# A selective-scan network on one core: dlt summed by TensorE in a PSUM bank and copied out by ScalarE, in place of a VectorE operation

### What is the reference?

```python
dbc = jnp.einsum('bkcl,krc->bkrl', xs, x_proj_w)
dlt, b, c = (dbc[:, :, :R], dbc[:, :, R:R + N], dbc[:, :, R + N:])
dlt = jnp.einsum('bkrl,kdr->bkdl', dlt, dt_proj_w) + dt_proj_b[None, :, :, None]
dlt = jax.nn.softplus(dlt)
dA = dlt[..., None] * A_log[None, :, :, None, :]
phi = jnp.exp(-jnp.cumsum(dA, axis=3))
dbx = dlt[..., None] * jnp.swapaxes(b, 2, 3)[:, :, None] * xs[..., None]
h = phi * jnp.cumsum(dbx / (phi + 1e-12), axis=3)
y = jnp.einsum('bkdln,bknl->bkdl', h, c) + Ds[None, :, :, None]
```

### Which lines change?

From run 3 on, VectorE's operation for dlt is gone. ScalarE reads the C bank twice instead of once: Abs with the bias, to the place where the exponential is made, and Relu with the bias, which is the positive part. The signal `dt_sb`, which says that the C bank has been read, comes with the Relu. VectorE writes the logarithm term to SBUF (`TL`) and not back into the C bank. TensorE multiplies the positive part and the logarithm term by the identity and sums them in the C bank (four float32 matmuls, at the start of piece 3), and ScalarE copies the sum to `DL` between its third and its last block of decays. The cumulative sum keeps its place on VectorE; its lower bound, read from the C bank, is then dlt itself.

```diff
+SUMMED_FROM = 3
...
+        dlt_psum = sig("dlt_psum", RUNS - SUMMED_FROM)
...
-                    f(u(DL[r % 2], PC), two_banks(C_BANK), ACT.Identity, bias=one("dtb", 128, r // 3))\
-                        .then_inc(dt_sb.sem, 1)
+                    if r < SUMMED_FROM:
+                        f(u(DL[r % 2], PC), two_banks(C_BANK), ACT.Identity, bias=one("dtb", 128, r // 3))\
+                            .then_inc(dt_sb.sem, 1)
+                    else:
+                        act.wait_ge(cs_ready.sem, cs_ready.at(b, r))
+                        act.wait_ge(g_ready.sem, g_ready.at(b, (r - 1) * NSTATE))
+                        f(u(CS[r % 2], PC), two_banks(C_BANK), ACT.Abs, bias=one("dtb", 128, r // 3))\
+                            .then_inc(sp_abs.sem, 1)
+                        f(u(DL[r % 2], PC), two_banks(C_BANK), ACT.Relu, bias=one("dtb", 128, r // 3))\
+                            .then_inc(dt_sb.sem, 1)
+
+                def dlt_copied(r):
+                    act.wait_ge(dlt_psum.sem, dlt_psum.at(b, r + 1 - SUMMED_FROM))
+                    f(u(DL[r % 2], PC), two_banks(C_BANK), ACT.Copy).then_inc(dlt_ready.sem, 1)
...
-                        softplus_abs(r + 1)
+                        if r + 1 < SUMMED_FROM:
+                            softplus_abs(r + 1)
                     decays(1)
...
                     guards(1)
                     guards(2)
                     decays(2)
+                    if SUMMED_FROM <= r + 1 < RUNS:
+                        dlt_copied(r + 1)
                     decays(3)
                     guards(3)
...
+                def dlt_sum(r):
+
+                    pe.wait_ge(sp_log1p.sem, sp_log1p.at(b, r + 1))
+                    for c0, cw in PC_CUTS:
+                        for k, at in enumerate((DL[r % 2], TL)):
+                            last = mm(PS[:, C_BANK + c0 // 512, 0:cw], ident, u(at + c0, cw), start=(k == 0),
+                                      stop=(k == 1))
+                    last.then_inc(dlt_psum.sem, 1)
+
                 for t in range(PIECES):
                     r, n = divmod(t, NSTATE)
+                    if n == DLT_AT and SUMMED_FROM <= r + 1 < RUNS:
+                        dlt_sum(r + 1)
...
-                    v.scalar_tensor_tensor(out=log_at(r), in0=log_at(r), scalar=LOG_MARGIN, in1=u(TW, PC),
+                    v.scalar_tensor_tensor(out=u(TL, PC) if r >= SUMMED_FROM else log_at(r), in0=log_at(r),
+                                           scalar=LOG_MARGIN, in1=u(TW, PC),
                                            op0=ALU.add, op1=ALU.min).then_inc(sp_log1p.sem, 1)
...
-                        if r + 1 < RUNS and n == slot(r, FIRST_DLT_AT, DLT_AT):
+                        if r + 1 < SUMMED_FROM and n == slot(r, FIRST_DLT_AT, DLT_AT):
                             dlt(r + 1)
```

### What does the profiler show before the change?

One profiled execution on the slowest core, in us unless ns is written; L12 is line 12 of the kernel. 1 busy time (PEld: TensorE's weight loads), 2 busy tenths in 40 slices (PEclk: granted clock), 3 DMA queues, 4 the chain that ended last, 5 costly groups with the idle time before them and its releaser, 6 DMA issues.

```text
span 5236.0 us, 52273 instructions
## 1 busy us (share of the span) xinstructions
PE 3657.2 (70%) x12456; PEld 1760.9 (34%) x12456; DVE 4422.2 (84%) x3889; ACT 3582.2 (68%) x4576; POOL 3815.2 (73%) x2252
## 2 busy tenths in 40 slices
PE   7766666669786666666877666666688766666668
PEld 4422222224532222222453222222245322222224
DVE  4599999996559999999555999999955599999995
ACT  4488888872548888886245888878624588887862
POOL 2299999991329999999132999999813299999981
PEclk8899999999889999999988999999997899999999
DMA  0122222220013222221001222222100122222210
GB/s 26 30 87 74 77 76 76 76 70 9 8 30 87 79 76 76 75 78 65 9 8 38 86 77 75 79 73 79 61 15 2 41 83 79 73 79 73 80 59 7
DMA packets 121678, 307.58 MB, mean 59 GB/s; under 512 B 24644, under 2 KB 25412, under 8 KB 120356
## 3 DMA queue, kind: packets, MB, share of 16 engines
q1 hardware_dynamic: 120900, 300.40, 18.6%
q10 hardware_dynamic: 448, 3.54, 0.2%
HBM read 290.87 MB, written 5.90 MB: 57 GB/s over the span
## 4 chain that ended last, share of the span: by engine, by line
issue 31%; PE 24%; DVE 23%; ACT 16%; POOL 4%; DVEq 1%; ACTq 1%; DMA 0%; SPq 0%; POOLq 0%
PE psum L835 12%; DVE work L1367 11%; DVE psum L1353 7%; ACT work L722 5%; ACT work L708 4%; PE psum L1035 3%; POOL work L502 2%; PE psum L1080 2%; ACT L708 2%; PE psum L898 2%; PE psum L882 2%; PE psum L1008 1%; POOL work L517 1%; ACT small L720 1%; ACT work L638 1%
## 5 line engine op out<-in xcount | busy, mean ns | idle before, releaser
L502 POOL TENSOR_TENSOR work<-work 128x768 f32<-128x768 f32 x1152 | 2076.9, 1820 | 50.2 <-ACT work L722 50.2
L1035 PE MATMUL psum<-work,packed_weights 128*128 128x512 f32 (+1 forms) x4608 | 1787.8, 513 | 151.8 <-DVE work L1324 36.8
L1008 PE MATMUL psum<-b_c_split_rows,state_selectors 96*128 96x512 bf16 x3168 | 809.5, 341 | 1205.9 <-DVE work L1367 1127.4
L517 POOL TENSOR_TENSOR work<-work,c_rows_spread 128x768 f32<-128x768 f32 x720 | 1314.4, 1826 | 186.0 <-DVE work L1367 185.6
L708 ACT ACTIVATE work<-work,neg_a 128x768 f32<-128x768 f32 x1152 | 1010.2, 926 | 620.3 <-PE psum L1035 603.3
L1367 DVE TENSOR_TENSOR_SCAN work<-work,small,psum 128x768 f32<-128x768 f32 x768 | 1389.3, 1809 | 45.3 <-DVE psum L1353 3.8
L722 ACT ACTIVATE work<-work,small,neg_a 128x768 f32<-128x768 f32 x1152 | 1147.9, 1023 | 24.1
L1035 PEld LDWEIGHTS psum<-work,packed_weights 128*128 128x128 f32 x4608 | 827.2, 200 | 918.1 <-issue 763.1
L1353 DVE TENSOR_TENSOR psum<-work,psum 128x768 f32<-128x768 f32 x1152 | 1084.9, 942 | 34.6 <-POOL work L502 26.6
L1008 PEld LDWEIGHTS psum<-b_c_split_rows,state_selectors 96*128 96x128 bf16 x3168 | 199.8, 99 | 1788.4 <-DVE work L1367 1568.0
L1367 DVE TENSOR_TENSOR_SCAN work<-work,psum 128x768 f32<-128x768 f32 x384 | 671.7, 1749 | 14.6 <-ACT work L708 8.9
(11 more groups left out here) (158 smaller groups left out, 3564.1 us busy)
## 6 DMA issues: line engine op xcount, KB each, us to landing
c_rows_spread<-c_rows SPq DMA_DIRECT2D x1440, 192.0 KB, 3.3
scan_input<-in_x SPq DMA_DIRECT2D x4, 864.0 KB, 6.6
b_c_split_rows<-work SPq DMA_DIRECT2D x24, 144.0 KB, 2.7
out<-work ACTq DMA_DIRECT2D x4, 864.0 KB, 4.8
b_c_split_rows<-work SPq DMA_DIRECT2D x24, 96.0 KB, 2.2
c_rows<-dt_and_c_rows SPq DMA_DIRECT2D x4, 384.0 KB, 3.9
b_c_split_rows<-work SPq DMA_DIRECT2D x24, 48.0 KB, 1.9
packed_weights<-in_pack SPq DMA_DIRECT2D x1, 1139.5 KB
```

Source lines behind the costliest of these rows:

```text
L502: nc.gpsimd.tensor_tensor(ring(G, t), ring(G, t), u(UX[r % 2], PC), ALU.mult)\
L517: nc.gpsimd.tensor_tensor(ring(A, t), ring(G, t), CR[:, k * PC:(k + 1) * PC], ALU.mult)\
L1008: last = mm(PS[:, bank + c0 // 512, 0:cw], spread, PBC[:, 2 * which + s, at + c0:at + c0 + cw], start=True, stop=True)
L1035: last = mm(PS[:, Y_BANK + c0 // 512, 0:cw], ident, ring(A, t)[:, c0:c0 + cw], start=(n == 0), stop=(n == NSTATE - 1), skip_group_check=True)
```

### How long did it take before?

| | before |
|---|---|
| median of three | 5225.92 us |
| the profiled execution, its own time | 5237.87 us |
| its span | 5236.0 us |
| VectorE (DVE) busy | 4422.2 us, 84% |
| GpSimd (POOL) busy | 3815.2 us, 73% |
| TensorE (PE) busy, matmuls | 3657.2 us, 70% |
| ScalarE (ACT) busy | 3582.2 us, 68% |

### What was predicted before the run?

The prediction took a cycle through ScalarE's busy stretch and VectorE's wait for dlt to bound the scan. Its sum was 5226 + 205 (dlt wait) + 31 (later C bank release) = 5462 us, range 5390 to 5515.

### Did it help?

Run time went up by 5.0%.

| | before | after |
|---|---|---|
| median | 5231.09 us (four runs, 5223.0 to 5241.94) | 5496.56 us (four runs, 5490.08 to 5501.35) |
| ratio to before | | 1.0502, 95% interval 1.0481 to 1.0522 |
| span of the profiled execution | 5236.0 us | 5499.6 us |
| mean granted clock of TensorE in it | 0.937 | 0.912 |

The account below looks back on a forecast made before the run.

Parts of the forecast that it names:

- the second term: TensorE's wait for the C bank: release behind Abs and Relu some 0.85 us later, about 37 x 0.85 = 31 us.
- the first: VectorE's cumulative sum stalls for ScalarE's dlt copy behind four decays: mean 3.4 us a run, times 60 is 205 us.

### Why was the prediction right, with one term too small?

**VectorE's saving is small and not the point.** The prediction had 52 us for the 60 operations that VectorE no longer makes. With the copy of dlt moved ahead of ScalarE's third block of decays (the Exp work of four pieces), and all the rest of the change kept, the kernel took 5221.63 us, 0.28% less than before (0.12% to 0.43%).

**The main cause: VectorE waits for a copy that stands behind four decays in ScalarE's order.** The prediction said that the cumulative sum of dlt would wait for ScalarE's copy and that the period of a run would grow with the wait, since ScalarE's busy stretch starts on a sum that VectorE's own later work releases. The trace shows 247.7 us of this wait in 60 runs, 4.1 us each; the kernel took 5496.56 us, and 5231.09 us before. Moving that one copy ahead of the block brought the wait to 1.5 us and the time to 5221.63 us. Adding a 0.19 us instruction behind the block to the unchanged kernel, and letting the cumulative sum wait for it, cost 180 us. The prediction had 205 us net; the rows give 247.7 - 52 = 196. The copy was taken at 0.88 us, from another reading of the bank, and took 0.79, which is 5 of the 9 us between the two.

**Why the saved operation bought nothing.** In such a cycle the engine with the most work no longer sets the period. The cycle runs from the decay that TensorE's sum releases, through softplus, eight guards (Sigmoid) and four decays (Exp), to the copy (20 to 22 us), and on through VectorE's pieces to the next such decay. An operation that VectorE loses ahead of the wait only makes the wait longer: with VectorE's operation kept and the copy replaced by the 0.19 us instruction the wait was 2.66 us a run, and 4.13 us with the operation gone and the copy of 0.79 us, so 0.60 us of the difference is the copy and the other 0.87 us the lost operation. At 68% busy over the span before, ScalarE looked free, but in that stretch it had no gap. The Trainium skill, "Perfetto Trace Analysis", section "Optimizing Scalar/DVE Operations", says that with a saturated VectorE it may make sense to move work to ScalarE. The two places tried here took 5497 and 5222 us, so the place decided it.

**The step that was mis-sized: the wait for C.** The C bank is the PSUM bank pair that holds both x and the C rows for VectorE's product, so TensorE can write C rows only when ScalarE has read x. The prediction took its later release (Abs and Relu read it, the release comes with the second) as 0.85 us in two runs of three, 31 us. Measured, VectorE's waits ahead of its product with C rose from 15.9 to 81.6 us, 66 us. The later release alone, put into the kernel before by a second reading of the bank, raised them to 45.2 us, 29 us more, which is about what the prediction had. The other 35 us or so it did not see at all: TensorE waits for the cumulative sum too and stood still for 3.9 us in the run looked at, and in the 4.5 us behind it the granted clock was 0.52, its level of 1.2 GHz, where the same stretch stood at 1.00 once the pause was filled with 14 matmuls of no use. At the low level TensorE's sums of pieces come late; the decay that waits for the first of them started 6.93 us behind the start of the cumulative sum, against 5.96 us with the pause filled and 5.39 us before. Over the 60 runs it is 6.8 to 7.0 us in the changed kernel, and 5.3 to 6.0 us in the two others. ScalarE carries that delay to its reading of the C bank, and TensorE and VectorE wait there. With the pause filled the waits for C were 47.1 us and the time 5453.07 us, 43 us less. The Trainium skill, "TensorE: Matmul & The Clock Gate", section "What's actually happening", has the idle state of the array at 1.2 GHz and the busy one at 2.4; this trace agrees, with 0.52 behind the pause and 1.00 without it.

**What was taken as free.** The prediction put TensorE's four added matmuls a run at nothing. They, the logarithm term in SBUF and the sum in the bank are all in the kernel of 5221.63 us. By the medians, 5237.86 before, less 52 saved, plus 24 for the second reading of the bank, would be 5210 us, so they may cost some 11 us together; that was not tried alone, and the 52 is an estimate. Abs, Relu and Copy came with no table load ahead of them. By the Trainium skill, "ScalarE: Activation LUTs", section "Table sets: the hidden batching unit", relu, copy, identity and abs are in every set of tables, and the trace agrees: Abs at 802.57 and Relu at 803.36 stand directly behind an Exp decay.

The sum by rows, 247.7 + 65.7 - 52 = 261 us, meets the 263.6 us between the spans. It lies above the forecast of 236 us (5462 us in all, where 5496.56 were measured) by the 35 us that the second term lacked, less 9 us by which the first was too large.

### What carries over to other kernels?

Before moving an operation to an engine with a low busy share, look at the stretch of that engine in which the operation must run: find the instruction that must come ahead of it in the order, when that one ends, and when the consumer wants the result. Put the operation ahead of a block of work that runs ahead of need, rather than behind it; here that was the difference between 5497 and 5222 us. And when a change makes TensorE wait, count what its lower clock costs behind the wait too.

### What did the runs show of the hardware?

Matmuls whose result nobody reads made the changed kernel faster: 14 of 256 columns in each of 60 pauses, and 43 us less by the medians, 37 us between the first and the last cumulative sum of the traced executions. Even the kernel before ran at the lower clock for a while behind a pause of 1.83 us, in front of four matmuls that took 2.39 us; the four of a piece seven microseconds later took 1.46:

```profile
787.92 2.39 PE L1035 MATMUL psum<-work,packed_weights 128*128 128x512 f32 x4 [1.83 <-DVE scan_input L1331]
...
794.94 1.46 PE L1035 MATMUL psum<-work,packed_weights 128*128 128x512 f32 x4
```

The granted clock from 787.9 to 792.4 us was 0.62; that such pauses cost the kernel before any time was not tried.
